# Variance by column tiles, half matmuls in the first attention, splits and diagonals off VectorE, and the first norm moved into the first layer

## The diff under test

Variance: before, four 128x1 matmuls with the squares as weights; after, four matmuls with `mean` (128 x 32) as weights, each in its own column tile, the squares moving. VectorE then selects and reduces instead of adding eps alone. The diagonals take another order of tokens.

```diff
         for t in range(TT):
-            mm = pe.matmul(self.bank(b)[:, t:t + 1], self.square_of(n)[:, t * P:(t + 1) * P],
-                           self.L.core.w("const", "mean", 0, 1), start=True, stop=True, skip_group_check=True)
+            mm = pe.matmul(self.var_bank(b)[t * QUAD:(t + 1) * QUAD, 0:P], self.L.core.w("norm", "mean"),
+                           self.square_of(n)[:, t * P:(t + 1) * P], start=True, stop=True, skip_group_check=True,
+                           tile_position=(0, t * QUAD))
...
-        dve.tensor_scalar(self.small_of(n)[:, 0, :], self.bank(b)[:, 0:TT], LN_EPS, None, ALU.add).then_inc(self.eps_in.sem, 1)
+        own = self.own[:, n % self.sets, :]
+        dve.scalar_tensor_tensor(own, self.var_bank(b)[:, 0:P], LN_EPS, self.L.core.w("norm", "own"), ALU.add, ALU.mult)\
+            .then_inc(self.own_in.sem, 1)
+        dve.wait_ge(self.own_in.sem, self.own_in.at(0, n + 1))
+        dve.tensor_reduce(self.small_of(n)[:, 0, :], own.rearrange("p (j c) -> p j c", j=TT), AX.X, ALU.add)\
+            .then_inc(self.eps_in.sem, 1)
...
+    def diag_by_scalar(self, act, b):
...
+        for j in range(TT):
+            act.activation(to[:, :, j, :], own[:, :, j, :], ACT.Copy, scale=self.small_of(n)[:, 1, j:j + 1])\
+                .then_inc(self.diag_in.sem, 1)
```

```diff
             for i in range(2):
-                pe.matmul(misc[:, i, :], w(("wq", "wk")[i], h * P, (h + 1) * P), xn(b), start=True, stop=True)\
-                    .then_inc(L["qk_ps"].sem, 1)
+                for c in range(2):
+                    mm = pe.matmul(misc[c * HD:(c + 1) * HD, i, :],
+                                   w(("wq", "wk")[i], h * P + c * HD, h * P + (c + 1) * HD), xn(b), start=True, stop=True)
+                mm.then_inc(L["qk_ps"].sem, 1)
...
-            pe.matmul(misc[:, 1, :], w("wl", h * P, (h + 1) * P), heads_out[:, g % 2, :], start=True, stop=True)\
-                .then_inc(L["joined"].sem, 1)
+            for c in range(2):
+                mm = pe.matmul(misc[c * HD:(c + 1) * HD, 1, :], w("wl", h * P + c * HD, h * P + (c + 1) * HD),
+                               heads_out[:, g % 2, :], start=True, stop=True)
+            mm.then_inc(L["joined"].sem, 1)
```

```diff
+        def load(sync):
+            sync.dma_start(x[:, 0:S], x_in[:, 0:S]).then_inc(landed["x0"], 16)
+            sync.dma_start(weights[order[0]][:, :], groups_in[order[0]]).then_inc(landed[order[0]], 16)
+            sync.dma_start(x[:, S:], x_in[:, S:]).then_inc(landed["x"], 16)
+            for g in order[1:]:
+                sync.dma_start(weights[g][:, :], groups_in[g]).then_inc(landed[g], 16)
...
-            if i - 1 not in NORMALISES_NEXT or i - 1 not in PLAN:
-                normalise(nc, core, f"n{i}")
```

```diff
@@ vector
-                        if n == 10:
-                            rest_part(dve, b + 1)
-                        if n == 12:
-                            last_part(dve, b + 1)
...
-                        if n == 6:
-                            nx.diag(dve, 0)
...
-                        if n == 12:
-                            nx.diag(dve, 1)
...
-                nx.diag(dve, 2)
@@ scalar
+                    if not ahead and n in (8, 13):
+                        nx.diag_by_scalar(act, (n - 8) // 5)
+                nx.diag_by_scalar(act, 2)
@@ gpsimd
+                    if b + 1 < B and n == REST_AT:
+                        pool.wait_ge(L["drive"].sem, L["drive"].at(0, k))
+                        rest_part(pool, b + 1)
+                        pool.wait_ge(L["split"].sem, L["split"].at(b + 1, 2))
+                    if b + 1 < B and n == LAST_AT:
+                        pool.wait_ge(L["drive"].sem, L["drive"].at(0, k))
+                        last_part(pool, b + 1)
+                        pool.wait_ge(L["split"].sem, L["split"].at(b + 1, 5))
```

More of the change, by code:

```diff
@@ L51, in __init__ @@
         for eng in (nc.tensor, nc.scalar, nc.vector, nc.gpsimd):
-            wait_weights(eng, core, "const", *groups)
+            wait_weights(eng, core, "norm", *(() if weights_later else ("const", *groups)))
         core.clear_spent(nc)
@@ L104, in batch @@
         return self.x[:, bass.ds(b * S, S)]
[L113 to L189, removed]
@@ L241, in centre @@
         L, n = self.L, b - self.first
-        if not self.last:
+        if self.given:
+            pe.wait_ge(L.core.landed["x" if b else "x0"], 16)
+        elif not self.last:
             pe.wait_ge(L["done"].sem, L["done"].at(0, self.steps * (b + 1)))
         pe.wait_ge(self.xn.sem, self.xn.at(0, self.free(b)))
-        pe.matmul(self.bank(b), L.core.w("const", "centre"), L.core.x[:, b * S:(b + 1) * S], start=True, stop=True,
+        pe.matmul(self.bank(b), L.core.w("norm", "centre"), L.core.x[:, b * S:(b + 1) * S], start=True, stop=True,
                   skip_group_check=True).then_inc(self.centred.sem, 1)
@@ L486, in _ @@
             def _(pe):
-                project(pe, 0)
-                for n in range(2):
-                    project_v(pe, 0, n)
+                first.centre(pe, 0)
+                first.centre(pe, 1)
+                first.var(pe, 0)
+                first.centre(pe, 2)
+                first.centre(pe, 3)
+                first.var(pe, 1)
+                first.var(pe, 2)
+                first.spread(pe, 0)
+                first.var(pe, 3)
+                wait_weights(pe, core, "mha")
+                pe.wait_ge(L["fi_xn"].sem, L["fi_xn"].at(0, 1))
+                project(pe, 0)
+                first.spread(pe, 1)
+                project_v(pe, 0, 0)
+                first.spread(pe, 2)
+                project_v(pe, 0, 1)
+                first.spread(pe, 3)
                 score(pe, 0)
@@ L519, in _ @@
             def _(act):
+                first.square(act, 0)
+                first.square(act, 1)
+                first.keep_by_scalar(act, 0)
+                first.keep_by_scalar(act, 1)
+                for b in range(2, B):
+                    first.square(act, b)
+                    first.keep_by_scalar(act, b)
+                wait_weights(act, core, "mha")
                 bias_qk(act, 0)
@@ L537, in _ @@
             def _(dve):
-                for n in range(2):
-                    add_v(dve, 0, n)
+                first.eps(dve, 0)
+                first.eps(dve, 1)
+                first.diag(dve, 0)
+                first.eps(dve, 2)
+                first.scale(dve, 0)
+                first.diag(dve, 1)
+                first.eps(dve, 3)
+                first.diag(dve, 2)
+                first.scale(dve, 1)
+                wait_weights(dve, core, "mha")
+                add_v(dve, 0, 0)
+                first.diag(dve, 3)
+                first.scale(dve, 2)
+                add_v(dve, 0, 1)
+                first.scale(dve, 3)
                 maxima(dve, 0)
@@ L573, in _ @@
                     nx.scale(dve, B - 1)
+            @block.sync
+            def _(sync):
+                load(sync)
             @block.gpsimd
             def _(pool):
+                for b in range(B):
+                    first.rstd(pool, b)
                 for p in range(SLOTS):
@@ L1102, in weight_total @@
             pe.wait_ge(L["rowsum"].sem, L["rowsum"].at(0, 2))
-            pe.matmul(acc[:, 0:2], core.w("const", "ones"), rowsum[:, :], start=True, stop=True,
+            pe.matmul(acc[:, 0:2], core.w("norm", "ones"), rowsum[:, :], start=True, stop=True,
                       skip_group_check=True).then_inc(L["total"].sem, 1)
@@ L1774, in mean_square @@
             for t in range(TT):
-                mm = pe.matmul(mix[:, t:t + 1], square[:, tok(t)], core.w("const", "mean", 0, 1), start=True,
+                mm = pe.matmul(mix[:, t:t + 1], square[:, tok(t)], core.w("norm", "mean", 0, 1), start=True,
                                stop=True, skip_group_check=True)
@@ L1781, in spread_rstd @@
             pe.wait_ge(L["eps"].sem, L["eps"].at(0, b + 1))
-            pe.matmul(mix[:, :], core.w("const", "ones"), diag[:, :, :], start=True, stop=True, skip_group_check=True)\
+            pe.matmul(mix[:, :], core.w("norm", "ones"), diag[:, :, :], start=True, stop=True, skip_group_check=True)\
                 .then_inc(L["spread"].sem, 1)
@@ L2219, in landmark_layer @@
         late = NextNorm(L, aux[:, :], last=True, shared=nx)
-        eye, ones = core.w("const", "eye"), core.w("const", "ones")
-        mean = core.w("const", "mean", 0, 1)
+        eye, ones = core.w("const", "eye"), core.w("norm", "ones")
+        mean = core.w("norm", "mean", 0, 1)
         score_scale = 1.0 / float(SH) ** 0.5
@@ L2794, in rstd_in @@
                     pool.wait_ge(L["eps"].sem, L["eps"].at(0, b + 1))
-                    pool.tensor_tensor(small[:, b, 1, :], small[:, b, 0, :], core.w("const", "minus_half", 0, TT),
+                    pool.tensor_tensor(small[:, b, 1, :], small[:, b, 0, :], core.w("norm", "minus_half", 0, TT),
                                        ALU.pow).then_inc(L["rstd"].sem, 1)
@@ L2805, in rstd_out @@
```

(14 more changed lines are left out.)

138 lines of the change are left out of this document (92 added, 46 removed).

## The computation

```python
def _layernorm(x):                       # no weights, eps 1e-5, over the 128 features
    return (x - mean(x)) / sqrt(var(x) + 1e-5)

x = x + attention_0(_layernorm(x))       # 16 heads of 64, softmax, batch 4, 512 tokens
x = x + ffn_0(_layernorm(x))
...
x = x + state_space_2(_layernorm(x))     # layer 10; another of the kind is layer 14
...

def step(h, inp):                        # the state space: 256 channels, 16 states
    d_t, b_t, c_t, u_t = inp
    dA = jnp.exp(d_t[:, :, None] * A)
    h = dA * h + (d_t * u_t)[:, :, None] * b_t[:, None, :]
    y = jnp.einsum('bdn,bn->bd', h, c_t)
    return (h, y)
```

## Baseline

| What | Value |
|---|---|
| Time, median of 3 runs | 2659.15 us (2653.92 to 2665.01) |
| The profiled execution: its own time | 2645.94 us |
| The profiled execution: its span | 2644.1 us |
| TensorE / VectorE / ScalarE / GpSimd busy over the span | 86% / 64% / 46% / 26% |
| First attention, 24.2 to 381 us: length, PE busy, DVE busy, granted clock | 356.8, 353.0, 236.0 us, 1.00 |
| First state space, 1760 to 1815 us: DVE, POOL, PE, ACT busy in 55 us | 51.98, 47.84, 45.27, 35.46 us |
| Second state space, 2435 to 2490 us: DVE, POOL, PE, ACT busy in 55 us | 52.44, 47.48, 45.55, 33.50 us |
| Eps step on DVE (128x4), about 50 of them | 0.15 to 0.16 us each |
| Diagonals on DVE (128x512), 39 in ordinary layers | median 0.691 us each |
| Diagonals on DVE in the state-space layers, 8 | 0.684 least, 1.286 median, 2.357 us most |

### Profiler output for the unedited kernel

The page is one execution under the profiler, slowest core; times in us unless marked ns, Lnnn a source line. Parts: engine busy times, 40 slices in busy tenths (PEclk is TensorE's granted clock), DMA queues, the critical chain, the costliest instruction groups (busy, mean ns, idle before and its releaser), DMA issues. The chain is left out here.

```text
span 2644.1 us, 29543 instructions
## 1 busy us (share of the span) xinstructions
PE 2278.3 (86%) x9592; PEld 991.5 (38%) x9632; DVE 1703.9 (64%) x2422; ACT 1208.4 (46%) x2392; POOL 686.6 (26%) x638
## 2 busy tenths in 40 slices
PE   8999999957569979887999779987889988978878
PEld 3333334412112224354555334433334436533333
DVE  5666665558877735543463664579995446569995
ACT  3555563148647853221342234356644422246652
POOL 1111110042211110021101010058871013048872
PEclk9999999969879989997967889999889999989989
DMA  3000000032000001000000000022210000022220
GB/s 156 1 1 1 1 1 0 0 48 41 9 2 1 1 30 67 1 1 1 0 1 1 0 0 0 0 89 90 84 60 1 0 1 2 1 65 92 92 74 16
DMA packets 23990, 68.32 MB, mean 26 GB/s; under 512 B 2784, under 2 KB 8992, under 8 KB 22944
## 3 DMA queue, kind: packets, MB, share of 16 engines
q1 hardware_dynamic: 22976, 65.66, 8.1%
q10 hardware_dynamic: 864, 0.79, 0.2%
HBM read 58.50 MB, written 1.57 MB: 23 GB/s over the span
## 5 line engine op out<-in xcount | busy, mean ns | idle before, releaser
L3791 POOL TENSOR_TENSOR l_drive<-l_du,l_bsb 128x1024 f32<-128x1024 f32 x126 | 299.7, 2400 | 50.4 <-DVE l_du L3688 28.2
L3373 PE MATMUL l_py<-l_state,w_const 128*128 128x512 f32 x512 | 271.3, 658 | 32.5 <-DVE l_state L3551 30.3
L3543 DVE TENSOR_TENSOR_SCAN l_state<-l_decay,l_drive 128x1024 f32<-128x1024 f32 x128 | 290.7, 2280 | 9.7 <-ACT l_decay L3484 7.7
L287 POOL TENSOR_TENSOR l_nx_small<-l_nx_small,w_const 128x4 f32<-128x4 f32 x50 | 53.7, 1075 | 870.4 <-DVE l_nx_small L281 870.4
L426 ACT ACTIVATE l_probs<-l_psp,l_stats 128x512 f32<-128x512 f32 x256 | 173.1, 683 | 150.4 <-DVE l_stats L436 150.4
L3484 ACT ACTIVATE l_decay<-l_delta,l_a 128x511 f32<-128x511 f32 x256 | 165.3, 681 | 143.5 <-DVE l_state L3543 143.3
L1301 DVE TENSOR_REDUCE l_tops<-l_ring 128x2 f32<-128x1024 f32 x128 | 151.5, 1221 | 46.0 <-PE l_ring L1292 45.6
L434 DVE TENSOR_REDUCE l_stats<-l_psp 128x2 f32<-128x1024 f32 x128 | 156.2, 1221 | 35.7 <-PE l_psp L388 35.0
L742 DVE SCALAR_TENSOR_TENSOR l_product<-l_psu,w_gated,l_first 128x512 f32<-128x512 f32 x104 | 78.1, 751 | 134.4 <-ACT l_first L716 134.0
L3373 PEld LDWEIGHTS l_py<-l_state,w_const 128*128 128x128 f32 x512 | 106.0, 211 | 154.0 <-issue 98.1
L1373 ACT ACTIVATE l_shared<-l_ring 128x512 f32<-128x512 f32 x256 | 138.9, 598 | 47.6 <-PE l_ring L1363 47.4
(11 more groups left out here) (609 smaller groups left out, 4325.9 us busy)
## 6 DMA issues: line engine op xcount, KB each, us to landing
l_bsb<-l_rows SPq DMA_DIRECT2D x64, 512.0 KB, 3.7
l_csb<-l_rows SPq DMA_DIRECT2D x32, 256.0 KB, 3.3
l_stack<-l_parts SPq DMA_DIRECT2D x84, 64.0 KB
w_gated<-in_gated SPq DMA_DIRECT2D x1, 3297.5 KB, 12.0
w_mha<-in_mha SPq DMA_DIRECT2D x1, 2568.5 KB, 13.4
w_ssm<-in_ssm SPq DMA_DIRECT2D x2, 1171.0 KB, 16.0
w_moe<-in_moe SPq DMA_DIRECT2D x1, 2248.0 KB, 18.3
w_const<-in_const SPq DMA_DIRECT2D x1, 1325.0 KB, 7.7
```

The source lines that it names most:

```text
L3373: mm = pe.matmul(py[:, t, :], eye, state[:, k % STATES, t, :], start=False, stop=k % NS == NS - 1, skip_group_check=True)
L3543: dve.tensor_tensor_scan(state[:, k % STATES, :, :].rearrange("p t s -> p (t s)"), decay[:, k % 2, :, :].rearrange("p t s -> p (t s)"), dr ...
L3791: pool.tensor_tensor(drive[:, k % RING, :, :], du[:, :, :], bsb[:, k // 2 % RING, k % 2, :].unsqueeze(1).to_broadcast([P, CT, S]), ALU.mult)\
```

## Expected

The prediction took TensorE to bound the first attention and VectorE the state spaces. Start 8, half-width projections 11, split 18 and diagonals 5 us, variance nothing, made 42 us off: 2618 us, range 2600 to 2641.

## On the chip

Run time went down by 1.4%.

| | Before | Changed |
|---|---|---|
| Time, median (lowest to highest), 4 runs each | 2656.53 us (2649.46 to 2665.01) | 2619.14 us (2616.23 to 2622.22) |
| Ratio changed / before, 95% interval | | 0.9858 (0.9826 to 0.9891) |
| Span of the profiled execution | 2644.1 us | 2616.8 us |
| Mean granted clock of that execution | 0.919 | 0.926 |

The kernel became 37.4 us faster by the medians, and 27.3 us by the two profiled executions. The profiled execution of the kernel before (2645.94 us) lies 10.6 us under its median.

The account below looks back on a forecast made before the run.

Parts of the forecast that it names:

- The start: Start of the kernel: first projection needs only its own batch, one norm and the attention weights' landing; 8 us off.
- Half-width projections: First attention: step from context to projection stops being a change of shape, 0.19 us each, 64 times; about 11 us off.
- The split: State spaces: two subtractions move from VectorE to GpSimd, perhaps 1.3 us each; six batches at about 3 us, 18 us off.
- The diagonals: State spaces: six diagonals, 1.29 us at the median, go to ScalarE, less the longer eps step; about 5 us off.
- The variance: About 60 norms: TensorE saves perhaps half of 0.95 us, shape changes and 0.4 us longer chain offset it; nothing.
- strongest way to a slower kernel: Norms and state spaces: longer variance step 24 us, GpSimd stalls 24 us, ending about 2675 us; slower 0.03.

## Looking back

### Why the prediction was right, and where its terms were not

The forecast was 2618 us with a range of 2600 to 2641, and 2619.14 was measured. The direction was right, and so were the two places that gain most. The main cause of the gain is the state spaces, as forecast: VectorE no longer does two subtractions of 32x512 beside a busy GpSimd. With those subtractions alone put back the kernel took 2627.6 us where the changed one took 2612.1 and the one before 2656.3. But of the four gains that were forecast three came out smaller and one at nothing, and that the sum was met to 1 us is in part luck.

**The start, forecast 8 us, measured 4.6.** The step that failed is "the projection needs only its own batch": true of the projection, which starts at 16.1 instead of 24.2 us, and not of the scores behind it. Their banks also hold the other three first norms, so they wait for all four and start at 24.15 instead of 28.02 us. With the start alone changed the first attention took 406.1 us instead of 410.7. With the first half of the scores waiting for two norms only they started at 23.33.

**Half-width projections, forecast 11 us, measured 6.** By its own terms, 0.19 us at 64 changes of shape, the forecast is 12. The price of a change was right: behind the context, whose weights have 64 columns, a full-width projection started 0.09 us later than a half-width one, and the next one another 0.11. The Trainium skill says (TensorEngine Tiling (Array Packing), Key Properties) that changing the tiling mode, and not only the tile, drains the engine; the trace agrees, with these 0.2 us a change. What failed is the count of 64. Only the half of the slots without a query projection gain, 0.20 us each (3.78 to 3.58 us). In the others the query projection waits for VectorE's add into x and starts 2.02 us behind the context in either form. With that wait taken away it started after 1.76 us, and then the scores behind it stood 0.3 us for their bank: in those slots the softmax sets the pace. With full width put back the first attention took 5.8 us more, and the kernel 7.2.

**The split, forecast 18 us, measured 16.** Near in size, by another sum. The forecast took 3.9 us a batch off VectorE, priced GpSimd at 1.3 us a subtraction with 7 us of room, and made it 3 us. GpSimd did them in 1.15 us each. VectorE lost 4.2 us in steps 10 and 12, but 2.0 us came back in step 13, where its two additions of 128x512 went from 2.62 to 4.62 us, because GpSimd, now with the subtractions in its queue, no longer had its gap there. One rule fits all these rows: a VectorE operation with two inputs in SBUF that meets a GpSimd operation ends only behind it. 32x512 took 0.68 us in the prologue, with GpSimd idle, and 2.0 us beside it; the scans and the reads, with one input in PSUM, took 2.28 and 1.20 us throughout. The Trainium skill states it so (SBUF — State Buffer, Who interferes with whom): a VectorE instruction with two SBUF inputs contends with a GpSimd instruction that reads SBUF, and one with at most one SBUF input does not. The trace agrees, with these four times. So the subtractions were dear on VectorE by a wait, and what failed is that GpSimd's room was taken as free: its work is itself what VectorE waits for. Six batches at 2.2 us give 13.5. The other 2.6 came in steps without the split, and there TensorE's granted clock differs: 0.91 over both layers with the subtractions on VectorE, 0.96 and 0.94 without. That the clock causes it is not shown, but the same sum of four matmuls was seen at 3.26 us at a granted clock of 0.59 and at 1.88 us at 1.00.

**The diagonals, forecast 5 us, measured nothing.** With them back on VectorE the two state spaces took 531.8 us together instead of 531.6. The price of 1.29 us was the median of eight of which none is near it: the six that moved took 1.84, 0.73 and 0.68 us in each layer, 6.5 us together. What failed is that ScalarE's room was taken as free. Where the first of them left VectorE, the scan waits 1.29 us for ScalarE's decay, since ScalarE now builds the diagonal first, and that step became 0.4 us shorter instead of 1.84.

**The variance, forecast nothing: 9.5 us gained in some stages, 14 lost in others.** The forecast let a saving of half of 0.95 us on TensorE and a cost of 0.4 us on VectorE cancel everywhere. They do not meet in the same places. The block on TensorE went from 0.81 to 0.35 us, the step into it grew by 0.10, so a norm saves 0.36 us wherever TensorE never stops. Four norms in each of four routed layers gave 1.3 to 1.8 us a layer, with the longer VectorE step in VectorE's idle time. In the state spaces, where VectorE is the bound engine, the same step cost 0.45 us each of four times. With the old form put back in all but the first norms, the routed, the bit, the first cell and the first attention layer took 9.5 us more, the state spaces 8.9 us less and the linear, landmark, pair and elu layers 5.1 less. Of the 8.9, 1.8 are the longer step and most of the rest lies in steps that hold nothing of a norm; why the form of the norms moves them and the 5.1 is not shown, only that the granted clock was higher in two of these places (0.97 instead of 0.96 and 0.94 in the state spaces, 0.83 instead of 0.77 in the pair attention). Outside the keep attention that kernel was 4.3 us shorter than the changed one. So a gain of the whole kernel by the variance is not shown, and the forecast of nothing stands, but not for its reason.

The forecast also named its strongest way to a slower kernel: the longer variance step on the path 60 times, 24 us, and GpSimd's extra work stalling drives and scans by 4 us a batch, 24 us. It did not come. By its own terms (42 us off, 48 back) it ends at 2665 us, not at the 2675 that the forecast gives. The longer variance step did not lie on the path nearly everywhere but in four places of the state spaces, and GpSimd's extra work held VectorE for 2.0 us a batch instead of 4.

**What the sum is made of.** The four forecast gains came to 4.6, 6, 16 and 0 us, 27 together where 42 was forecast, and the variance adds nothing that is shown. The parts do not simply add up in the state spaces: the whole change gave 16.8 us there, the split put back 16.1, the old variance 8.9 the other way. Stage by stage, the traces outside the keep attention differ by 31 us, the same to 0.3 us in two pairs: 11.6 from the start and the first attention, 16.8 from the state spaces, 5.8 from the routed layers and 2.1 from the bit and the cell layers, less 5.0 in four stages that the change hardly touches (linear, landmark, pair, elu). Why those four grew stays open; with the old variance back they took as long as before.

**Much of the rest is the clock.** The medians differ by 37 us in one set and by 44 in another, the first two traces by 27. The keep attention, whose code changes only in its norms, took 472.9, 469.5, 465.7, 463.1 and 460.3 us in five executions, at a granted clock of 0.84, 0.86, 0.87, 0.88 and 0.90, with VectorE busy 329 to 331 us in each. The Trainium skill says (TensorE: Matmul & The Clock Gate, Seeing it yourself) that only TensorE has this gate; the trace agrees, since no other engine's time moves. Two traces of the very same kernel before differed by 7.5 us of span, of which 7.2 were this stage. What makes the kernel before draw the lower clock more often, if it does, stays open. So does a part of the 13 us by which the kernel with only the start changed was timed under the one before: its first attention explains 4.6, and its pair attention, 81.9 instead of 85.7 us at a granted clock of 0.81 instead of 0.78, another 3.8.

### What to carry to other kernels

Before moving work off a bound engine, look at what its operations take alone: where one takes three times that beside another engine, the price is a wait, and the wait moves to the next operation of that kind if the other engine becomes busier. Count a saving slot by slot against the releaser of the next instruction, including waits that guard only the second of two outputs; here half of the slots could not take it. Small matmuls with one moving column are worth recasting as column tiles where TensorE never stops: 0.36 us a norm here, with no loss from the two longer steps where VectorE has room, and 0.45 us lost where VectorE is the bound engine. A saving that shows in the stages of a trace has to be set against the stages that grew: here 9.5 us stood against 14.

### What the runs showed of the hardware

VectorE operations with two inputs in SBUF ended only behind GpSimd's: 0.68 us alone and 1.9 to 2.0 us beside it for 32x512, and 4.62 us for two of 128x512 that take 1.29 us alone. It goes the other way too: GpSimd's read of the state took 2.80 us instead of 2.35 beside a VectorE addition. One stage, equal but for its norms, ran 460.3 to 472.9 us by the granted clock of TensorE (and 465.7 and 472.9 in two executions of one kernel). The course of the granted clock repeated from execution to execution in some stages (the first state space took 266.5 and 266.6 us in two executions of the changed kernel, at the same clock) and changed in another (the keep attention). A shorter step of VectorE in the state spaces (6.67 instead of 7.86 us) came with longer steps 1 and 7 (5.72 instead of 4.62 us, 5.64 instead of 4.63), so a stage with TensorE close behind the bound engine has to be judged by its whole length.
